# The new x of the first attention layer: summed by VectorE, or in a PSUM bank by TensorE

## The edit

For each batch TensorE first multiplies the identity by the base of x (512 columns) into the bank, and then adds the adjacency and its transpose with an identity that is scaled by half the gate (`gident`, made once by GpSimd), so that the bank holds the new x. VectorE takes the moments from the bank and no longer writes x. ScalarE copies the bank to `x_sb`: batch 0 before the fold of pair 2, batch 1 before that of pair 5, batch 2 after the last fold, batch 3 after the last router. GpSimd's normalization of batches 0 to 2 waits for that copy; VectorE normalizes batch 3 from the bank.

```diff
 # GpSimd
             pool.wait_ge(S["gam_ok"], 2)
+            pool.wait_ge(S["ident_ok"], 2)
+            pool.tensor_scalar(gident, ident[:, :], gam[:, 3:4], None, ALU.mult).then_inc(S["gident_ok"], 1)
...
                     link(pool, "pool_step", n, ins)
+                    pool.wait_ge(S["x1_ok"], b + 1)
                     for t in (2 * b, 2 * b + 1):
                         pool.tensor_scalar(ln_sb[:, t, :], x_sb[:, t, :], mv[:, t, 0:1], rstd[:, t:t + 1],
 # ScalarE
+            def new_x(b):
+                act.wait_ge(S["stat1_ok"], 2 * b + 2)
+                if b == B - 1:
+                    act.wait_ge(S["ln_ok"], T)
+                act.copy(x_sb[:, 2 * b:2 * b + 2, :], ps[adjT_bank(b)].rearrange("p (i n) -> p i n", i=2)).then_inc(S["x1_ok"], 1)
...
                 for a in PAIRS_OF[b]:
+                    if a in (2, 5):
+                        new_x(b - 1)
                     act.wait_ge(S["wrT_ps"], a + 1)
...
+                if b == B - 1:
+                    new_x(b - 1)
                 if b:
                     router(b - 1)
             router(B - 1)
+            new_x(B - 1)
 # VectorE
             def new_x(b):
                 dve.wait_ge(S["asum_ps"], b + 1)
-                dve.wait_ge(S["base_ok"], 2 * b + 2)
-                dve.wait_ge(S["gam_ok"], 2)
                 for i in range(2):
-                    t = 2 * b + i
-                    dve.scalar_tensor_tensor(out=x_sb[:, t, :], in0=ps[adjT_bank(b)][:, i * N:(i + 1) * N], scalar=gam[:, 3:4],
-                                             in1=x_sb[:, t, :], op0=ALU.mult, op1=ALU.add).then_inc(S["x1_ok"], 1)
-                for i in range(2):
-                    t = 2 * b + i
-                    dve.wait_ge(S["x1_ok"], t + 1)
-                    moments(t, "stat1_ok")
+                    ins = dve.bn_stats(stats[:, 2 * b + i, :], ps[adjT_bank(b)][:, i * N:(i + 1) * N])
+                link(dve, "dve_step", n, ins)
+                for i in range(2):
+                    dve.bn_aggr(mv[:, 2 * b + i, :], stats[:, 2 * b + i, :]).then_inc(S["stat1_ok"], 1)
...
-                    dve.tensor_scalar(ln_sb[:, t, :], x_sb[:, t, :], mv[:, t, 0:1], rstd[:, t:t + 1],
+                    dve.tensor_scalar(ln_sb[:, t, :], ps[adjT_bank(b)][:, i * N:(i + 1) * N], mv[:, t, 0:1], rstd[:, t:t + 1],
                                       ALU.subtract, ALU.mult).then_inc(S["ln_ok"], 1)
 # TensorE
             def adjacency_T(b):
-                pe.wait_ge(S["adj_ok"], 2 * b + 2)
                 if b == B - 1:
                     pe.wait_ge(S["m_ok"], PAIRS)
                 elif b:
                     pe.wait_ge(S["route_ok"], b)
+                pe.wait_ge(S["gident_ok"], 1)
+                pe.wait_ge(S["base_ok"], 2 * b + 2)
+                bank = ps[adjT_bank(b)]
+                pe.matmul(bank, ident[:, :], x_sb[:, 2 * b:2 * b + 2, :].rearrange("p i n -> p (i n)"), start=True, stop=False,
+                          skip_group_check=True)
+                pe.wait_ge(S["adj_ok"], 2 * b + 2)
                 for i in range(2):
-                    pe.matmul(ps[adjT_bank(b)][:, i * N:(i + 1) * N], ident[:, :], adj[:, 2 * b + i, :], start=True, stop=False,
+                    pe.matmul(bank[:, i * N:(i + 1) * N], gident, adj[:, 2 * b + i, :], start=False, stop=False,
                               skip_group_check=True)
                     for j in range(2):
-                        mm = pe.matmul(ps[adjT_bank(b)][:, i * N + j * P:i * N + (j + 1) * P],
-                                       adj[:, 2 * b + j, i * P:(i + 1) * P], ident[:, :], start=False, stop=(j == 1),
+                        mm = pe.matmul(bank[:, i * N + j * P:i * N + (j + 1) * P],
+                                       adj[:, 2 * b + j, i * P:(i + 1) * P], gident, start=False, stop=(j == 1),
                                        skip_group_check=True)
                 mm.then_inc(S["asum_ps"], 1)
```

More of the change, by code:

```diff
@@ L76, in program @@
         rT = big[:, 24064:24576].rearrange("p (c n) -> p c n", c=C)
+        gident = big[:, 23040:23168]
         ctxT_all = big[:, 0:8192].rearrange("p (a n) -> p a n", a=PAIRS)
@@ L195, in program @@
             sim_ps sim_ok sig_ok kvrT_ps kvrT_ok a_ps a_ok wkr_zero wrT_ps wrT_ok fold_ps fold_ok woT_ps woT_ok m_ps m_ok
-            gam_ok adj_ok asum_ps stat_ok base_ok x1_ok stat1_ok rstd_ok ln_ok
+            gam_ok gident_ok adj_ok asum_ps stat_ok base_ok x1_ok stat1_ok rstd_ok ln_ok
             lnT_ps lnT_ok logit_ps route_ok onehot_ok rank_ps pos_ok slot_ok scat_out scat_mid
@@ L765, in new_x, with normalize @@
                 dve.wait_ge(S["asum_ps"], b + 1)
-                dve.wait_ge(S["base_ok"], 2 * b + 2)
-                dve.wait_ge(S["gam_ok"], 2)
+                for i in range(2):
+                    ins = dve.bn_stats(stats[:, 2 * b + i, :], ps[adjT_bank(b)][:, i * N:(i + 1) * N])
+                link(dve, "dve_step", n, ins)
+                for i in range(2):
+                    dve.bn_aggr(mv[:, 2 * b + i, :], stats[:, 2 * b + i, :]).then_inc(S["stat1_ok"], 1)
+            def normalize(b):
+                dve.wait_ge(S["rstd_ok"], 1)
                 for i in range(2):
                     t = 2 * b + i
-                    dve.scalar_tensor_tensor(out=x_sb[:, t, :], in0=ps[adjT_bank(b)][:, i * N:(i + 1) * N], scalar=gam[:, 3:4],
-                                             in1=x_sb[:, t, :], op0=ALU.mult, op1=ALU.add).then_inc(S["x1_ok"], 1)
-                for i in range(2):
-                    t = 2 * b + i
-                    dve.wait_ge(S["x1_ok"], t + 1)
-                    moments(t, "stat1_ok")
-            def normalize(b):
-                dve.wait_ge(S["rstd_ok"], 1)
-                for t in (2 * b, 2 * b + 1):
-                    dve.tensor_scalar(ln_sb[:, t, :], x_sb[:, t, :], mv[:, t, 0:1], rstd[:, t:t + 1],
+                    dve.tensor_scalar(ln_sb[:, t, :], ps[adjT_bank(b)][:, i * N:(i + 1) * N], mv[:, t, 0:1], rstd[:, t:t + 1],
                                       ALU.subtract, ALU.mult).then_inc(S["ln_ok"], 1)
```

## The program it belongs to

```python
A_learned = sigmoid(sim) * (sim >= kth_largest_of_the_row)       # 256 x 256, for each of 4 batches
A_learned = (A_learned + swapaxes(A_learned, -1, -2)) * 0.5
gamma = sigmoid(gamma_raw)
x = x + (1 - gamma) * layernorm(x) + gamma * A_learned           # the new x
# next layer: sigmoid(layernorm(x) @ router_w) picks one of 8 experts for each token,
# whose gated feed-forward output is added; then cross attention and a quantized feed-forward follow
```

## The kernel as it stood

| | |
|---|---|
| time, median of 3 | 483.1 us (482.69 to 483.57) |
| profiled execution | 482.81 us, span 480.9 us |
| granted TensorE clock, mean | 0.959 |
| busy: PE, DVE, ACT, POOL | 88%, 73%, 57%, 33% |
| 11.00 to 77.75 us (top-k and folds): PE, DVE, ACT, POOL busy | 52.91, 64.73, 33.53, 46.31 us |
| 77.75 to 94.00 us (last adjacency, routers, positions): PE busy, clock | 10.01 us, 0.50 |
| 94.00 to 104.74 us (scatter): PE, DVE busy | 0.00, 1.02 us |

### Its profile

How to read it: one execution, slowest core, us unless ns; L and a number is a source line. 1 busy time by engine, 2 the same in 40 slices (tenths; PEclk the granted TensorE clock), 3 DMA queues, 4 the chain that set the end, 5 groups by cost and what they waited for, 6 DMA issues and landing times.

```text
span 480.9 us, 8622 instructions
## 1 busy us (share of the span) xinstructions
PE 421.2 (88%) x2896; PEld 301.1 (63%) x2896; DVE 352.1 (73%) x857; ACT 274.8 (57%) x684; POOL 156.9 (33%) x282
## 2 busy tenths in 40 slices
PE   5879985328999989999999999999999989889974
PEld 2466764324566654667777777777777757666742
DVE  3999996405777743899778787788787784658784
ACT  3456451213777750148767666676666675558874
POOL 4987543150000006554344333444333440101100
PEclk9999896558999999999999999999999999999999
DMA  6983187971111112700000000000000000000001
GB/s 198 313 233 124 48 303 262 357 233 44 37 42 37 34 35 66 253 32 1 0 1 3 1 0 1 2 0 2 1 1 1 0 1 3 0 1 0 23 22 46
DMA packets 32651, 33.23 MB, mean 69 GB/s; under 512 B 10592, under 2 KB 27488, under 8 KB 32352
## 3 DMA queue, kind: packets, MB, share of 16 engines
q1 hardware_dynamic: 31840, 30.59, 20.1%
q0 software_dynamic: 768, 2.10, 1.4%
HBM read 27.96 MB, written 4.72 MB: 68 GB/s over the span
## 4 chain that ended last, share of the span: by engine, by line
PE 75%; DVE 10%; ACT 7%; issue 3%; DMA 2%; POOL 1%; SPq 0%; ACTq 0%; POOLq 0%; DVEq 0%
PE psum L1297 16%; PE psum L1228 8%; PE psum L1320 6%; PE psum L1309 6%; PE psum L1366 6%; PE psum L1342 6%; PE psum L1330 5%; PE psum L1230 3%; PE psum L1087 3%; PE psum L1436 2%; PE psum L1073 2%; DVE big L932 2%; PE psum L1265 1%; DVE ln_sb L949 1%; PE psum L1253 1%
## 5 line engine op out<-in xcount | busy, mean ns | idle before, releaser
L1297 PE MATMUL psum<-lnT,a_all 128*128 128x256 f32 x384 | 91.1, 387 | 1.0 <-ACT lnT L606 0.7
L1297 PEld LDWEIGHTS psum<-lnT,a_all 128*128 128x128 f32 x384 | 70.4, 190 | 21.1 <-issue 11.5
L932 DVE TENSOR_TENSOR big<-psum,rope_sb 128x768 f32<-128x768 f32 x64 | 58.2, 951 | 34.0 <-PE psum L1297 33.9
L415 POOL TENSOR_TENSOR big<-big 64x512 f32<-64x512 f32 x31 | 39.2, 1265 | 114.9 <-DVE big L932 114.9
L623 ACT ACTIVATE ln_sb<-psum,nmax 128x256 f32<-128x256 f32 x128 | 60.1, 481 | 19.8 <-DVE nmax L940 19.8
L949 DVE TENSOR_SCALAR ln_sb<-ln_sb,rsum 128x256 f32<-128x256 f32 x128 | 62.6, 549 | 1.1
L635 ACT COPY big<-psum 128x512 f32<-128x512 f32 x64 | 34.4, 589 | 45.2 <-PE psum L1330 45.2
L940 DVE TENSOR_REDUCE nmax<-psum 128x2 f32<-128x512 f32 x64 | 41.2, 685 | 7.6 <-PE psum L1320 7.4
L416 POOL TENSOR_TENSOR big<-big 64x512 f32<-64x512 f32 x31 | 39.6, 1276 | 1.8
L1228 PE MATMUL psum<-wst,lnT 128*32 128x512 f32 x120 | 36.1, 593 | 0.7 <-DVE wst L842 0.2
L1320 PE MATMUL psum<-kvrT,big 64*128 64x256 f32 x256 | 36.3, 402 | 0.0
(11 more groups left out here) (210 smaller groups left out, 923.7 us busy)
## 6 DMA issues: line engine op xcount, KB each, us to landing
big<-in_L_ffn_gate_w_dram SPq DMA_DIRECT2D x1, 4096.0 KB, 15.6
big<-in_L_ffn_up_w_dram SPq DMA_DIRECT2D x1, 4096.0 KB, 14.3
big<-in_L_ffn_down_w_dram SPq DMA_DIRECT2D x2, 2048.0 KB, 13.9
big<-in_L_xattn_Wq_dram SPq DMA_DIRECT2D x1, 2048.0 KB, 12.0
big<-in_L_xattn_Wo_dram SPq DMA_DIRECT2D x1, 2048.0 KB, 10.9
big<-in_L_xattn_w_kc_q_dram SPq DMA_DIRECT2D x1, 1536.0 KB, 17.1
moe_in<-zero SPq DMA_DIRECT2D x1, 1280.0 KB, 6.8
ln_sb<-moe_in SPq DMA_DIRECT2D x10, 128.0 KB, 2.1
```

What stands on the lines that cost most here:

```text
L932: ins = dve.tensor_tensor(prod[:, s % 2, at, :], q, rope_sb[:, k], ALU.mult)
L1297: mm = pe.matmul(ps[bank + j // 2][:, (j % 2) * N:(j % 2 + 1) * N], a_all[:, p, c, at:at + P], lnT[:, c, b * N:(b + 1) * N], start=(c == 0 ...
```

## On the chip

New time over old: 1.0116, so slower.

| | kernel before | changed kernel |
|---|---|---|
| median, runs | 483.04 us, 9 | 489.54 us, 9 |
| ratio, 95% interval | 1 | 1.0116 (1.0095 to 1.0136) |
| profiled execution, span | 482.81, 480.9 us | 485.81, 483.9 us |
| mean granted clock of it | 0.959 | 0.966 |

The change made the kernel slower, by 1.2%. One of the nine runs took 577.27 us at a mean clock of 0.744; the ratio leaves it out, and the others lie between 485.38 and 490.69 us, with a median of 489.05 us, 6.0 us above the kernel before. The profiled execution is from the low end of them: its trace carries only 3.0 us of the loss.

A forecast was written before the change was run, and what follows sets the result against it. VectorE looked like the limit, but the chain ran through TensorE and ScalarE from 27 to 70.06 us. Terms 2.6 + 1.0 + 0.7 - 1.8 = +2.5 us, plus 0.4 us for the load, gave 486.0 us, between 483.2 and 488.2.

The forecast's parts named there:

- 2.6 us of products: TensorE's 512-column base product, about 0.86 us each, lies on the chain in batches 0, 1 and 2; free in batch 3.
- 1.0 us of copies: Two ScalarE copies, 0.59 us each, stand ahead of copies TensorE waits for, each costing about 0.5 us.
- 0.7 us of waiting for GpSimd: Batch 0's router waits some 0.7 us for GpSimd's normalization, which now waits for ScalarE's copy.
- The loads: Second expert weights' load, released by the last fold moving over 4 us, may slow the scatter: 0.4 us added.
- the two adds at the end: VectorE's adds, 0.88 us per batch, lie on the chain only in the last two batches: 1.8 us gained.
- half clock in batch 1: Base product on TensorE's chain would cost more than 2.6 us if batch 1 ran at half clock; no size given.
- the way to a faster kernel: Batch 3's product keeps full clock; last adjacency 1.9 not 3.8 us, router saves 1.4: 482.7 us; over 0.2% faster: 0.10.
- the forecast's 2.5 us: Net loss from products 2.6, copies 1.0 and GpSimd wait 0.7 less adds 1.8 us, before 0.4 us for the load.

## Afterwards

### Why the prediction was wrong

The change made the kernel slower, as forecast, but the median came out at 489.5 us (489.05 us without the run of 577 us) where 486.0 was forecast, within 483.2 to 488.2.

**The main cause.** The change takes work from VectorE and gives it to TensorE and ScalarE, whose chain of waits is then the longer one up to batch 2: VectorE waits 3.22 us for the sum of batch 2, and that at full clock. The chain is lengthened by a product of 512 columns per batch and by ScalarE copies ahead of copies that TensorE waits for. That is shown by removal: with the products taken out and the copies moved to VectorE the kernel took 483.9 us beside 483.4 us of the kernel before (ratio 1.0004, 0.9988 to 1.002), while the products taken out alone left 487.2 us (ratio 1.0062), and the copies moved alone left 488.6 us (1.0105). The product added alone to the kernel before cost 2.2 us.

**What VectorE gains.** Forecast: 0.88 us each in batches 2 and 3. Nearly right in the traces: in batch 2, from the sum to the next top-k round, 1.05 us instead of 1.95 us; in batch 3, from the sum to the last router, 3.26 us (82.71 to 85.97) instead of 3.91 us (81.62 to 85.53), 0.65 us less, since VectorE's normalization from the bank takes 1.00 us and not 0.73 us. In batch 2 VectorE's wait for TensorE grew from 0.92 to 3.22 us, so nothing of the relief in earlier batches arrives.

**What TensorE's chain loses.** Forecast: 2.6 us of products, 1.0 us of copies, 0.7 us of waiting for GpSimd; 4.3 us up to the sum of batch 2. This step held. The product took 0.86, 1.13 and 1.12 us in batches 0, 1 and 2. A copy took 0.60 us, but the second one held TensorE up by only 0.30 us (its spacing of 2.64 us beside 2.34 us without a copy), where 0.5 us was forecast. The router of batch 0 started 1.74 us later, released by GpSimd. The last products of batch 2's sum began at 71.42 us, against 69.41 us in the first trace of the kernel before, which had half clock around 50 us, and against 67.24 us in a second trace of the same code up to there, which like the changed kernel's had full clock: 4.2 us later at like clock.

**The loads: the step that failed.** The second expert weights are loaded after the last fold, which sits on the same chain. The forecast gave 0.4 us to that, and let the two adds at the end count in full. In the traces the way from the tokens' positions to TensorE's start in the expert stage grew from 10.95 us to 12.8 us (94.24 to 107.03) and 13.2 us (94.64 to 107.88), 1.8 and 2.3 us more; in the two kernels with spare products on TensorE it was 13.2 us against 11.8 us, 1.4 us more. So the term measures 1.4 to 2.3 us. With one wait more in the kernel before, which held the second load back by 4.6 us from the last fold to the last top-k, the kernel took 2.05 us more, and that way 12.7 us. The Trainium skill says in "DMA: Bandwidth & Descriptors", section "Issuing engines are not separate DMA queues", that DMAs from different engines run on the same 16 DMA engines and interleave. The traces agree: the loads, issued by SyncE, and the scatters, issued by GpSimd, were under way together at a DMA share of 1.09 from 92 to 104 us (1.06 in the kernel before), and the awaited scatter took 5.94 and 6.39 us, with the last load landing 5.5 and 6.2 us after its issue, instead of 4.41 us with 1.4 us.

The same way also swallowed savings. With products and ScalarE copies both gone, the second load was issued at 74.56 us, 0.7 us later than in the kernel before, the positions came at 92.48 us, 1.3 us earlier, and TensorE started at 105.30 us, 0.6 us later. The forecast's -1.8 us for the two adds was counted as if it reached the end. With products and ScalarE copies gone the adds are still off VectorE, with a copy of 0.67 us there for each batch in their place (batch 3's behind its normalization). By the forecast's prices 1.1 us should have been left, an estimate, and the kernel was no faster than before. How much of the 1.8 us is lost on this way was not measured by itself.

**The clock: not in the sum.** The forecast named half clock in batch 1 as a cost, without a price, and had the clock mainly as the way to a faster kernel, where the last adjacency keeps full clock. That happens: it was full there in the second profiled execution of the changed kernel. But it also fell to half in batch 2's adjacency, between 70 and 74 us, in that same execution, where the rows from the base product to the end of the sum took 4.6 us instead of 2.9. With spare products that kept TensorE at full clock up to 92 us the changed kernel took 486.5 us and not 488.7 us, in four runs of another set. The difference to the kernel before shrank from 5.5 us to 3.55 us, so by an estimate from these medians and from the time by which the spare products delayed the last adjacency, 0.9 to 2.0 us of the loss is the clock's doing.

**The number.** The two profiled executions of the changed kernel, 485.81 and 486.07 us, sit on the forecast of 486.0, and that is luck: against the kernel before, the positions came 0.45 and 0.85 us later, by a kinder clock, where 2.5 us was forecast, and the way behind them took 1.8 and 2.3 us more, where 0.4 us was. Put together, the forecast's 2.5 us, 1.4 to 2.3 us for the loads and 0.9 to 2.0 us for the clock make 4.8 to 6.8 us. Measured were 6.0 us in the first set of runs and 5.5 us in the second (488.71 against 483.18). This sum is an estimate and no proof, as the terms do not simply add. The way from the positions to the expert stage depends on how long after the second load's issue they come: in the changed kernel 18.4 and 16.4 us after it, with a way of 12.8 and 13.2 us; with the copies moved 19.3 us and with the product alone 19.9 us, with a way of only 11.75 and 11.97 us.

**What stays open.** No trace shows an execution of the changed kernel near its median; both traces are from 486 us. So it is argued, and not shown, how the loss splits between loads and clock in a typical execution, and where the other 3 us or so lie between the traced executions and the median. Part of them can lie at the very end, which the change does not touch: with the products taken out the kernel was 3.0 us behind the kernel before when it began to issue the output's transfers (447.63 against 444.64 us), and 4.3 us behind at the end of the span. The parts also fit only roughly: by the ratios the product costs 1.9 us alone, and taking it out gives back 3.2 us with the copies in place and 4.9 us with the copies moved (1.0105 to 1.0004, of two sets).

### What to carry to other kernels

An engine that is busy for 97% of a stretch need not be its only limit: here VectorE was busy for 64.73 of 66.75 us, and an idle time of 0.92 us with TensorE as its releaser, at the point where the chains meet, said that TensorE's chain was as long. In another execution of the same code, at full clock, VectorE did not wait there at all. Where two chains are that close, taking work from one gains next to nothing, and what it adds to the other is paid for. Ask of each lengthened chain what else it releases: the last fold also releases a load, and its delay arrived by a way that savings ahead of the positions do not shorten (1.3 us saved there in one trace, TensorE's start still 0.6 us later). And one trace is one execution: where the times spread over 5 us or more, read the clock of the stretch in two traces before a difference is put down to the code.

### What the runs showed of the hardware

- TensorE's clock fell at different places in executions of the same kernel: 1.00 from 68 to 76 us in one trace of the changed kernel and 0.79 in the other, while from 76 to 92 us it was 0.70 and 0.85. Ahead of the falls inside the folds stood a router with small products (8 columns, 1.06 us for eight) between waits of 0.3 to 0.7 us; but the same router stood in the trace in which the clock did not fall there. The Trainium skill tells in "TensorE: Matmul & The Clock Gate", section "HAM oscillation — how this bites in real kernels", of a kernel whose waits for DMA send TensorE back to half clock in every pass of its loop. Here too the clock fell again and again, but around short waits for other engines, and not at the same place in every execution. With spare products in these waits the clock stayed at 1.00 in one trace of each kernel, up to 92 and 86 us.
- The product with 512 float32 columns took 0.86 us at full clock behind other products, 1.12 us behind a wait, and 1.90 us behind a wait at half clock.
- The scatter that TensorE waits for took longer, by and large, the longer the weight loads went on beside it: 4.41 us where the last load landed 1.4 us after the scatter's issue, 4.90 and 5.25 us at 2.4 and 2.8 us, and 5.4 to 6.4 us at 3.7 us and more, over ten traces.
